# An iterative matrix inverse in 64x64 tiles of the TensorE array, one per head, instead of block-diagonal pairs of heads

### What is the reference?

```python
def iterative_inv(mat, n_iter=6):
    I = jnp.eye(mat.shape[-1], dtype=mat.dtype)
    K = mat
    scale = jnp.max(jnp.sum(K, axis=-2), axis=-1)[:, :, None, None]
    V = jnp.swapaxes(K, -1, -2) / scale
    for _ in range(n_iter):
        KV = K @ V
        V = 0.25 * V @ (13.0 * I - KV @ (15.0 * I - KV @ (7.0 * I - KV)))
    return V
kernel1 = softmax(Q @ Kl.T); kernel2 = softmax(Ql @ Kl.T); kernel3 = softmax(Ql @ K.T)
SV = kernel1 @ iterative_inv(kernel2) @ (kernel3 @ V)
```

### What was edited?

The copies `gbd` and `ybd` go. Each matmul of a pair of heads becomes two, one per head, on the 64 partitions and 64 output partitions of that head: rows and columns 0 to 63 of the array for the first head of the pair, 64 to 127 for the second. This holds for `square`, `times_T`, `kernel2_square` and `inverse_kv`. The moving operand is 64 + 16 = 80 columns wide instead of 128 in the first two, and 16 instead of 80 in `inverse_kv`. The square is still copied by ScalarE, scaled and without blocks, in one operation per half instead of two; the first state is scaled by one VectorE operation instead of four.

```diff
-        g = two("g", [P, NP, MW])
-        gbd = two("gbd", [P, NP, P])
-        ybd = two("ybd", [P, NP, P])
-        tt = two("tt", [P, NP, MW])
+        g = two("g", [P, NP, SW])
+        ys = two("ys", [P, NP, M])
+        tt = two("tt", [P, NP, SW])
...
-            def state_bd(l, i, k, c):
...
-                for q in range(2):
-                    act.activation(half(gbd[l], q)[:, pairs(c), M * q:M * q + M], half(g[l], q)[:, pairs(c), 0:M], ACT.Copy).then_inc(a_state_bd, 1)
-            def square_bd(l, i, k, c):
+            def copy_square(l, i, k, c):
                 act.wait_ge(a_square_psum, step(l, i, k, c))
-                for q in range(2):
-                    act.activation(half(ybd[l], q)[:, pairs(c), M * q:M * q + M], half(pA(l, c), q)[:, :, 0:M],
-                                   ACT.Copy, scale=1.0 / 256).then_inc(a_square_bd, 1)
+                act.activation(ys[l][:, pairs(c), :], pA(l, c)[:, :, 0:M], ACT.Copy, scale=1.0 / 256).then_inc(a_square_copied, 1)
...
             def state_X(l, i):
...
-                for q in range(2):
-                    dve.tensor_tensor(half(g[l], q)[:, 0:4, 0:M], half(bank[l][1], q).rearrange("p (a n) -> p a n", a=4)[:, :, M * q:M * q + M],
-                                      bc(col(half(r4[l], q)[:, 0:4]), [64, 4, M]), ALU.mult)
-                    dve.tensor_tensor(half(g[l], q)[:, 4:6, 0:M], half(bank[l][2], q)[:, 0:2 * P].rearrange("p (a n) -> p a n", a=2)[:, :, M * q:M * q + M],
-                                      bc(col(half(r4[l], q)[:, 4:6]), [64, 2, M]), ALU.mult).then_inc(a_state_X0, 1)
+                dve.tensor_tensor(g[l][:, :, 0:M], bank[l][1][:, 0:NP * M].rearrange("p (a n) -> p a n", a=NP),
+                                  bc(col(r4[l][:, :]), [P, NP, M]), ALU.mult).then_inc(a_state_X0, 1)
...
             def kernel2_square(l, i):
                 for p in range(NP):
-                    last = mm(bank[l][1 + p // 4][:, P * (p % 4):P * (p % 4) + P], k2T[l][:, p, 0:P], k2T[l][:, p, 0:P], start=True, stop=True)
+                    for q in range(2):
+                        block = half(k2T[l], q)[:, p, M * q:M * q + M]
+                        last = mm(half(bank[l][1], q)[:, M * p:M * p + M], block, block, start=True, stop=True)
...
             def square(l, i, k, c):
-                pe.wait_ge(a_state_bd, 2 * step(l, i, k, c))
                 if k == 0:
+                    pe.wait_ge(a_state_X0, now(l, i))
                     pe.wait_ge(a_state_w0, 2 * now(l, i))
                 else:
                     pe.wait_ge(a_state, step(l, i, k - 1, c))
+                pe.sem_inc(waited, 1)
                 for p in range(NP // 2):
-                    last = mm(pA(l, c)[:, p, :], gbd[l][:, NP // 2 * c + p, :], g[l][:, NP // 2 * c + p, :], start=True, stop=True)
+                    for q in range(2):
+                        pair = half(g[l], q)[:, NP // 2 * c + p, :]
+                        last = mm(half(pA(l, c), q)[:, p, :], pair[:, 0:M], pair, start=True, stop=True)
...
             def times_T(l, i, k, c):
                 pe.wait_ge(a_T, step(l, i, k, c))
+                pe.wait_ge(a_square_copied, step(l, i, k, c))
+                pe.sem_inc(waited, 1)
                 for p in range(NP // 2):
-                    last = mm(pZ(l, c)[:, p, :], ybd[l][:, NP // 2 * c + p, :], tt[l][:, NP // 2 * c + p, :], start=True, stop=True)
+                    for q in range(2):
+                        at = NP // 2 * c + p
+                        last = mm(half(pZ(l, c), q)[:, p, :], half(ys[l], q)[:, at, :], half(tt[l], q)[:, at, :], start=True, stop=True)
...
             def inverse_kv(l, i):
                 pe.wait_ge(a_state, step(l, i, ITERS - 1, 1))
+                pe.sem_inc(waited, 1)
                 for p in range(NP):
-                    last = mm(bank[l][1][:, SW * p:SW * p + SW], k2[l][:, p, :], g[l][:, p, 0:SW], start=True, stop=True)
+                    for q in range(2):
+                        last = mm(half(bank[l][1], q)[:, D * p:D * p + D], half(k2[l], q)[:, p, M * q:M * q + M],
+                                  half(g[l], q)[:, p, M:SW], start=True, stop=True)
```

More of the change, by code:

```diff
@@ L50, in build @@
     SW = M + D
-    MW = P
     assert S == P and B % 4 == 0 and M == 64 and C1 == 64 and R == 512
@@ L219, in build @@
          a_scale_max, a_scale_inverted, a_scale_rows, a_scale_psum, a_scale_spread, a_residual_bias, a_residual_v,
-         a_kernel2_square_psum, a_kernel3_v_psum, a_inv_sums3, a_state_w0, a_state_X0, a_state_bd, a_state_carry,
-         a_square_psum, a_square_bd, a_T, a_YT_psum, a_state, a_kernel1T_psum, a_kernel1T, a_inverse_kv_psum,
+         a_kernel2_square_psum, a_kernel3_v_psum, a_inv_sums3, a_state_w0, a_state_X0, a_state_carry,
+         a_square_psum, a_square_copied, a_T, a_YT_psum, a_state, a_kernel1T_psum, a_kernel1T, a_inverse_kv_psum,
          a_inverse_kv_bd, a_attended_psum, a_inv_sums1, a_attended, a_attendedT_psum, a_attendedT,
@@ L229, in build @@
             "a_scale_max a_scale_inverted a_scale_rows a_scale_psum a_scale_spread a_residual_bias a_residual_v "
-            "a_kernel2_square_psum a_kernel3_v_psum a_inv_sums3 a_state_w0 a_state_X0 a_state_bd a_state_carry "
-            "a_square_psum a_square_bd a_T a_YT_psum a_state a_kernel1T_psum a_kernel1T a_inverse_kv_psum "
+            "a_kernel2_square_psum a_kernel3_v_psum a_inv_sums3 a_state_w0 a_state_X0 a_state_carry "
+            "a_square_psum a_square_copied a_T a_YT_psum a_state a_kernel1T_psum a_kernel1T a_inverse_kv_psum "
             "a_inverse_kv_bd a_attended_psum a_inv_sums1 a_attended a_attendedT_psum a_attendedT "
@@ L270, in pA @@
         def pA(l, c):
-            return bank[l][2 * c][:, 0:NP // 2 * MW].rearrange("p (a n) -> p a n", a=NP // 2)
+            return bank[l][2 * c][:, 0:NP // 2 * SW].rearrange("p (a n) -> p a n", a=NP // 2)
         def pZ(l, c):
-            return bank[l][2 * c + 1][:, 0:NP // 2 * MW].rearrange("p (a n) -> p a n", a=NP // 2)
+            return bank[l][2 * c + 1][:, 0:NP // 2 * SW].rearrange("p (a n) -> p a n", a=NP // 2)
         def now(l, i):
@@ L463, in _ @@
             for l in range(2):
[L464 to L467, removed]
+                pool.memset(k2[l][:, :, :], 0.0).then_inc(memsets_done, 1)
                 pool.memset(wbd[l][:, :, :], 0.0).then_inc(memsets_done, 1)
@@ L471, in _ @@
                 for q in range(2):
-                    pool.wait_ge(memsets_done, 17 + 2 * l + q)
+                    pool.wait_ge(memsets_done, 9 + 2 * l + q)
                     pool.memset(half(wbd[l], q)[:, :, 2 * D + q:2 * D + q + 1], 1.0).then_inc(memsets_done, 1)
-            pool.wait_ge(memsets_done, 21)
+            pool.wait_ge(memsets_done, 13)
             def norm_pow(l, i, count):
@@ L643, in copy_svT @@
                 act.activation(svT[l][0:64, 1, :], bank[l][3][0:64, P:2 * P], ACT.Copy).then_inc(a_attendedT, 1)
-            def state_bd(l, i, k, c):
[L647 to L650, removed]
-                for q in range(2):
-                    act.activation(half(gbd[l], q)[:, pairs(c), M * q:M * q + M], half(g[l], q)[:, pairs(c), 0:M], ACT.Copy).then_inc(a_state_bd, 1)
-            def square_bd(l, i, k, c):
+            def copy_square(l, i, k, c):
                 act.wait_ge(a_square_psum, step(l, i, k, c))
-                for q in range(2):
-                    act.activation(half(ybd[l], q)[:, pairs(c), M * q:M * q + M], half(pA(l, c), q)[:, :, 0:M],
-                                   ACT.Copy, scale=1.0 / 256).then_inc(a_square_bd, 1)
+                act.activation(ys[l][:, pairs(c), :], pA(l, c)[:, :, 0:M], ACT.Copy, scale=1.0 / 256).then_inc(a_square_copied, 1)
             def phase(a, i, do_tail, do_front, do_norm):
                 b, i_tail, i_front = other(a, i)
-                if not do_tail:
-                    state_bd(a, i, 0, 0)
-                    state_bd(a, i, 0, 1)
                 for c in range(2):
-                    square_bd(a, i, 0, c)
+                    copy_square(a, i, 0, c)
                 if do_front:
@@ L670, in phase @@
                 for c in range(2):
-                    state_bd(a, i, 1, c)
-                for c in range(2):
-                    square_bd(a, i, 1, c)
+                    copy_square(a, i, 1, c)
                 if do_tail:
@@ L678, in phase @@
                 for c in range(2):
-                    state_bd(a, i, 2, c)
+                    copy_square(a, i, 2, c)
                 for c in range(2):
[L681 to L685, removed]
+                    copy_square(a, i, 3, c)
                 if do_front:
@@ L688, in phase @@
                 for c in range(2):
-                    state_bd(a, i, 4, c)
-                for c in range(2):
-                    square_bd(a, i, 4, c)
+                    copy_square(a, i, 4, c)
                 if do_front:
@@ L695, in phase @@
                 for c in range(2):
-                    state_bd(a, i, 5, c)
-                for c in range(2):
```

(21 more changed lines are left out.)

### Where does the old version spend its time?

How to read it: one execution, slowest core, us unless ns; L and a number is a source line. 1 busy time by engine, 2 the same in 40 slices (tenths; PEclk the granted TensorE clock), 3 DMA queues, 4 the chain that set the end, 5 groups by cost and what they waited for, 6 DMA issues and landing times.

```text
span 1470.1 us, 23986 instructions
## 1 busy us (share of the span) xinstructions
PE 1226.8 (83%) x7498; PEld 1063.0 (72%) x7498; DVE 1012.9 (69%) x2249; ACT 729.4 (50%) x1559; POOL 311.7 (21%) x382
## 2 busy tenths in 40 slices
PE   3678988889888888888747656469999999999997
PEld 1567777777777777777635444359999899899996
DVE  1777666577776666776458667457778677787774
ACT  1155555455555555556525535435455455545542
POOL 7111011001110101010023333233232232332320
PEclk9799999899999999999969979879999999999998
DMA  8000000000000000000001532567666666586642
GB/s 187 1 1 1 1 1 0 0 0 0 0 0 0 0 0 0 0 1 1 1 0 43 157 100 93 168 182 186 174 180 174 166 178 173 138 204 184 172 122 65
DMA packets 120104, 112.23 MB, mean 76 GB/s; under 512 B 11424, under 2 KB 109536, under 8 KB 118240
## 3 DMA queue, kind: packets, MB, share of 16 engines
q1 hardware_dynamic: 119264, 109.85, 27.8%
q0 software_dynamic: 768, 1.57, 0.4%
HBM read 76.27 MB, written 22.54 MB: 67 GB/s over the span
## 4 chain that ended last, share of the span: by engine, by line
PE 36%; DVE 7%; issue 3%; ACT 3%; POOL 2%; DMA 1%; SPq 0%; DVEq 0%; POOLq 0%; ACTq 0%
PE ps L1714 10%; PE ps L1715 4%; PE ps L1694 3%; PE ps L1729 3%; PE ps L1696 3%; PE ps L1695 3%; PE ps L1697 3%; PE ps L1698 3%; DVE lg L1243 1%; DVE mx L1236 1%; DMA slots_dram<-slr 1%; DVE dw_lo L1272 1%; DVE dw L1257 1%; DVE ze L1249 1%; POOL rrn L522 1%
## 5 line engine op out<-in xcount | busy, mean ns | idle before, releaser
L809 ACT ACTIVATE hraw<-ps,b1T 128x512 f32<-128x512 f32 x192 | 132.3, 689 | 208.8 <-PE ps L1698 188.2
L652 ACT ACTIVATE gbd<-g 64x192 f32<-64x192 f32 x384 | 138.9, 362 | 190.7 <-DVE g L1016 103.4
L1714 PE MATMUL ps<-w_hl,h_hi 128*128 128x384 f32 x768 | 229.6, 355 | 4.4 <-DVE eo L1334 4.3
L1352 DVE TENSOR_TENSOR h_lo<-hraw,h_hi 128x512 fp32r<-128x512 f32 x192 | 145.7, 760 | 75.3 <-ACT h_hi L814 74.3
L1476 PE MATMUL ps<-g,gbd 128*128 128x128 f32 x1152 | 161.5, 291 | 38.4 <-ACT gbd L652 37.8
L1715 PE MATMUL ps<-w_hl,h_lo 128*128 128x192 f32 x768 | 192.7, 251 | 0.0
L1476 PEld LDWEIGHTS ps<-g,gbd 128*128 128x128 f32 x1152 | 143.6, 195 | 65.1 <-ACT gbd L652 51.4
L1483 PE MATMUL ps<-tt,ybd 128*128 128x128 f32 x1152 | 152.7, 283 | 10.6 <-DVE tt L1005 10.6
L1714 PEld LDWEIGHTS ps<-w_hl,h_hi 128*128 128x128 f32 x768 | 144.5, 188 | 15.4 <-DVE eo L1334 5.2
L1483 PEld LDWEIGHTS ps<-tt,ybd 128*128 128x128 f32 x1152 | 139.4, 193 | 20.5 <-DVE tt L1005 17.9
L1715 PEld LDWEIGHTS ps<-w_hl,h_lo 128*128 128x128 f32 x768 | 146.4, 191 | 6.9
(11 more groups left out here) (232 smaller groups left out, 2496.0 us busy)
## 6 DMA issues: line engine op xcount, KB each, us to landing
w2raw<-in_L_ffn_w_dram SPq DMA_DIRECT2D x32, 576.0 KB, 6.2
w1raw<-in_L_ffn_w_dram SPq DMA_DIRECT2D x32, 384.0 KB, 3.9
w1raw<-in_L_ffn_w_dram SPq DMA_DIRECT2D x64, 192.0 KB, 4.6
eog<-eo SPq DMA_DIRECT2D x128, 96.0 KB, 2.3
comb_dram<-cwT SPq DMA_DIRECT2D x16, 512.0 KB, 3.2
slots_dram<-slm SPq DMA_DIRECT2D x4, 2048.0 KB, 7.7
xsm<-slots_dram SPq DMA_DIRECT2D x32, 256.0 KB, 3.4
xsm<-slots_dram SPq DMA_DIRECT2D x64, 128.0 KB, 3.2
```

The costliest lines, as they stand in the source:

```text
L652: act.activation(half(gbd[l], q)[:, pairs(c), M * q:M * q + M], half(g[l], q)[:, pairs(c), 0:M], ACT.Copy).then_inc(a_state_bd, 1)
L809: act.activation(hraw[t % 2][:, :], ps[:, t % 2, :], ACT.Gelu, bias=b1T[:, bass.ds(n, 1)]).then_inc(c_gelu, 1)
L1352: dve.tensor_tensor(h_lo[t % 3][:, :], hraw[t % 2][:, :], h_hi[t % 3][:, :].bitcast(F32), ALU.subtract).then_inc(c_hidden_low, 1)
L1714: mm(ps[:, 2 + a, 0:2 * C], h_hi[t % 3][:, rows], w2_hl[q][:, k, :], start=(k == 0), stop=False)
```

### How fast was the old version?

| what | us |
|---|---|
| time, median of 3 runs (lowest to highest) | 1469.46 (1469.13 to 1476.45) |
| span of the profiled execution | 1470.1 |
| TensorE busy in the span, matmuls (weight loads) | 1226.8 (1063.0) |
| VectorE busy | 1012.9 |
| ScalarE busy | 729.4 |
| GpSimd busy | 311.7 |
| `gbd` copies on ScalarE (L652), 384 of 64x192 | 138.9 |
| `ybd` copies on ScalarE (L658), 384 of 64x192 | 124.9 |
| `square` matmuls (L1476), 1152 instructions | 161.5 |
| `times_T` matmuls (L1483), 1152 instructions | 152.7 |

### What was predicted before the run?

The prediction took TensorE's in-order queue to bound the attention stage, about 34 us of work and 5 to 6 us waiting a phase. 1.7 + 5 - 2 = 4.7 us, over 16 phases 75 us, gave 1395 us (1330 to 1470).

### What happened to the run time?

The edit saved 4.2% of the run time.

The changed kernel takes 1409.28 us (median of 4 runs, 1400.36 to 1418.91), the kernel before 1469.3 us. The ratio is 0.9584, with a 95% interval of 0.9542 to 0.9627: faster by about 60 us.

A forecast was written before the change was run, and what follows sets the result against it.

The forecast's parts named there:

- 4.7 us: Attention stage: net gain forecast per phase, 1.7 + 5 - 2, over 16 phases 75 us.
- the granted clock: Attention stage: TensorE's clock was read as 0.97, that is nearly always 2.4 GHz.
- the wait for the copy: First squaring of a phase: TensorE waits 1.69 us for the state copy; nearly all 1.7 us come back.
- The groups of matmuls: Groups of 12 full-array instructions become 24 on partly overlapping quarters: 1.2 us a group, 0.4 less, 12 groups, 5 us a phase.
- The copies: ScalarE's state copies and half its square copies go; only part lies on the path, the state copy at the first squaring.
- The changes of tile size: Alternating 128 and 64 rows costs about 0.16 us a change; some 24 a phase, half in idle time, cost 2 us.
- The way to the slower side: Quarters don't overlap, groups keep their time, every size change costs: 2.1 us lost a phase, 1503 us; slower by over 0.5%: 0.19.

### Why was the prediction right, and where its sum was not?

**The direction and the size held:** 1395 us (1330 to 1470) was forecast, and 1409.3 us measured. But the sum came near by two errors against each other: it gave each phase 4.7 us where the change saves 6.6 at the full clock, some 30 us too little over 16 phases, and it left out the 58 us that the loop's jumps give back. That it ended 14 us off is luck.

**The main cause.** The change makes a phase of the attention 6.6 us shorter (41.28 to 34.66 us at the full clock), about 100 us over the stage. With TensorE's loop written out, so that it never jumps back, all of it arrives: the changed kernel then takes 1357.1 us, the kernel before, written out in the same way, 1474.8 us, a gain of 117.7 us. With the loop as it is, only 60 us are left, because five jumps back leave TensorE idle for 2.64 to 2.94 us each; its granted clock falls from 1.00 to 0.50 there and stays so for 24 us (184.6 to 208.4 us at the first; 17 us at the last), and these phases take 43.6 to 46.5 us. Added up over the 15 phases from one scale spread to the next, the kernel with the jump takes 584.0 us and the one without 526.1 us: 58 us given back. The longer waits at the five jumps are about 12 us of that (13.7 in all, less 0.28 each); the other 46 us are an estimate of what the lower clock cost.

**The step that failed** is the granted clock: the forecast read 0.97 from the kernel before, called it "nearly always 2.4 GHz", carried it over to a kernel with other waits, and had no term for the jump. Before, the state copy kept TensorE waiting 1.7 us at the start of every phase, jump or not, and the jump hid behind it; written out, that kernel is no faster (ratio 1.0028). Taking the copy away uncovered the jump, and it also grew: in the kernel before the squares start after 1.78 us of idle, so its jump took no longer than that, while the changed one takes 2.64 us or more. The trace shows that the changed loop has its instructions loaded anew in every pass, nine transfers of 16 KB, where the kernel before has none; that this is the reason for the growth is argued, not tested. The forecast counted the wait for the copy as a gain of 1.7 us for every phase; it is 1.4 us (1.69 to 0.28) in phases without a jump, and in those with one the wait grows by about 1 us.

**The groups of matmuls** were forecast at 1.2 us instead of 1.6 to 1.7, 5 us a phase, less 2 us for changes of tile size. In a phase at the full clock the squares and the products with T keep TensorE busy for 13.0 us instead of 19.3, 0.5 us less for each of the 12 groups; all its work in the phase, with `kernel2_square`, `inverse_kv` and the changes of size in it, takes 5.3 us less where 3 were forecast. This is the term that made the 4.7 us too small. The reason held only in part: the forecast had the two quarters overlap. With the heads of one quarter one after the other instead of in turns, the loads of a group take 1.07 us instead of 0.89, and a phase 1.6 us more; full arrays take 1.42 us for 12. Most of the gain is thus that one quarter instruction is short: 45 ns without turns, 37 with them, against 118 for a full one. The Trainium skill, TensorEngine Tiling (Array Packing), Key Properties, says that different tiles can load weights and multiply in parallel; the 45 against 37 ns agree with some overlap of that kind.

**The copies** were forecast to matter only where TensorE waits for them. With the state copy put back on ScalarE (and no jump) a phase at the full clock takes 37.04 us, 2.3 more than without. So of the 6.6 us, if the parts add, 2.3 are the state copy and 1.6 the turns of the quarters; the remaining 2.7 are the smaller instructions, the halved copies of the square and the first state in one operation, which no run told apart. The total of that run, 1451.3 us, shows how much the clock adds: it fell to 0.71 to 0.84 in every second phase.

**The changes of tile size** were forecast at 0.16 us each, 2 us a phase on the path. Where quarters follow full-array work directly, the weight loads wait about 0.22 us ahead of them (326.14 to 326.37 us in the changed kernel) and 0.09 us behind them. The Trainium skill, in the same section, says that a change of tiling mode drains the engine; a wait of 0.22 us agrees with that. The price of one change is thus near the forecast; what all of them cost in a phase no run told apart.

**The way to the slower side**, quarters without overlap at the old time, did not come: they don't even need the overlap to be faster.

**What stays open** is what decides whether the clock falls. Idle alone doesn't: the kernel before kept it through waits of 1.7 us in 11 of 14 phases, while the kernel with the state copy put back lost it in every second phase with no idle over 1.3 us. The quarter tiles alone don't either: without jump and copy, and with the quarters taking turns, all 14 phases ran at 1.00. But with the heads of one quarter one after the other, and no jump, the clock fell for about 7 us in one phase, 2 us behind an idle of 1.1 us. The jump is shown to be what lowers it in the changed kernel; that less use of the array makes it easier to lose is only argued.

### What carries over to other kernels?

Before you count the gain of taking a wait away, ask what else is hidden in that wait: here it was the jump of the engine's loop, which cost nothing behind a copy and 58 us in the open, with the lower clock that followed it. Ask also whether the change lengthens the loop: one with many more instructions can have a longer jump. Read the granted clock phase by phase, before and after, and compare phases at the same clock; a total mixes the work saved with the clock lost. Where a tuned inner part leaves one engine waiting only at the loop's end, write the loop out on that engine alone and measure again.

### What did the runs show of the hardware that was not expected?

- One of the two passes of a 64x64 float32 matmul with 80 moving columns, weight load included, takes 45 ns in a row of the same quarter and 37 ns in turns of two quarters; one of a 128x128 matmul takes 118 ns, with 128 moving columns or with 80. A quarter of the weights costs about a third of the time.
- A jump back on TensorE took 2.64 to 2.94 us of idle in a loop whose instructions were loaded anew in each pass (nine transfers of 16 KB), and at most 1.78 us in the kernel before, whose loop of 528 matmul instructions instead of 864 showed no such transfer. 2.4 us of work put ahead of the longer jump shortened its idle only to 1.82 to 2.05 us.
- After that idle the engine ran at 1.2 GHz for 17 to 24 us though it was busy nearly throughout, so a jump made its phase 9 to 12 us longer. In two kernels without a jump, the one with the state copy put back and the one with the heads of a quarter one after the other, the clock fell with no idle over 1.3 us.
